# Taking PE's fill products out of a four-layer kernel, all but the first fourteen

## The chip, the cores and the metric

The kernel runs on one core of one Trainium2 chip. The metric is device time in microseconds for one launch, the median of several runs. Within the core, PE (TensorE) does matrix products, DVE (VectorE), ACT (ScalarE) and POOL (GpSimd) do the rest, and SP issues most of the DMAs. PE's weight loads have a row of their own, PEld. The engines run side by side and meet through semaphores only.

## The reference

The input x has 2 batches of 512 tokens with 128 features, the context 2 batches of 77 rows. Four layers follow one another, each on the normalised x and each added to x:

```python
x = x + _L0_xattn_ref(_layernorm(x), ctx, ctx, Wq, Wk, Wv, Wo)       # 16 heads of 8
x = x + _L0_ffn_ref(_layernorm(x), W1, W2, Wr)                       # 8 experts of 512, gates of the top 2
x = x + _L1_xattn_ref(_layernorm(x), ctx, mask, rms, q_w, kv_w, o)   # 4 heads of 32, rope, mask
x = x + _L1_ffn_ref(_layernorm(x), W, Wp, bp, sim, temp, Wd, Wu)     # base + one of four low-rank terms
return x
```

All of it is computed in 32-bit floats; the fill products are no part of it.

## The kernel before

The 1024 tokens are 8 tiles of 128. The first attention works on a batch (4 tiles) at a time, the three layers behind it on quarters of 2 tiles. Each engine has one program, written out by hand in one order; a step starts when it is its turn on its engine and its semaphores have been raised. There is no planner.

PE's program (the block that begins at L952) goes in three parts.

- **Front.** Keys of the first attention (L1140), transposes of the first batch's normalised x (`transposes_first`, L958), queries (`q_proj`, L1000), the same for the second batch, between them `nat_first` (L1014), scores for the row maxima. `max_rows(0)` (L1035) turns the maxima into rows for the scores' contraction; ACT and DVE copy them into `Qaug` (`m_rows`, `m_rows_odd`, L570), and `scores(0, u)` (L1065) follows, each for one exponential of ACT (`exps`, L356). `v_proj` (L1046), `nat_second` (L1028), `weighted_values` (L1077) and `sums` (L1082) lie between them.
- **Middle.** The loop over `UNITS` = 64 units: each has `down(u)` (L1238) and `up(u + 4)` (L1223, L1224, L1227) of the expert layer, and at fixed places steps of the two last layers for quarters that are done.
- **Tail.** The last quarter's attention and two quarters' last layer, L1390 to L1416. In order: `transposes(2, 3)` (L985), `q1_proj(3)` (L1249), `transposes(3, 2)`, `nat1(3)` (L1259, L1261), `projections(2)` (L1306), `turn(3, t)` (L1267), `last_values` (L1284), `gated_down_rows(2)` (L1312), `last_out1` (L1290), `last_product(2)` (L1325), `transposes(3, 3)`, `projections(3)`, `base_product(3)` (L1318), `gated_down_rows(3)`, `last_product(3)`. DVE's tail alternates with it: `rotate` (L748), `subtract_max` (L757, L758), `lengths` (L798), `choose_one` (ends in L818), `last_normalise` (L774, L775), `residual1` (L518), `finish` (L851). `lengths(3)` comes behind `finish(2)` in DVE's program, and `residual1(3)` waits for both `last_out1(0)` and `last_out1(1)`.

Between these steps stand fill products. `idle_turns(n, bank)` (L989) issues n products of a zeroed tile `warm` with itself, 128 by 512, into a PSUM bank that is free at that time; `keep_clock(n, bank)` (L1328) does the same with the identity and the first expert's weights. Neither waits for a semaphore or raises one, and their output is overwritten before anything reads that bank.

Of the kernel before, what the change touches and what calls it, by code (L numbers as in the profile page):

```python
# [54 lines left out]
def fused_layers(nc, x, ctx_nat, ctx_t, ctx_4, mask, c0, w0, c1, w1, up_w, down_w, out):  # L55
# [9 lines left out]
    with ExitStack() as ctx:  # L65
# [887 lines left out]
        def _(pe):  # L953
            def transposes_first(b):

                pe.wait_ge(z0_ok[b], 1)
                for t in range(NT):
                    last = nc.tensor.transpose(PS[:, 0, t * P:(t + 1) * P], Z[:, b * NT + t, :], ident)  # L958
                last.then_inc(zt0_ps[b], 1)

            def transposes(layer, q):

                if layer == 1:
                    pe.wait_ge(z_ok[q], 1)
                elif layer == 2:
                    pe.wait_ge(y_used, E * (q + 1))
                else:
                    pe.wait_ge(x_ok[q], 2)
                bank = (TURN1, TURN2, TURN3)[layer - 1][q]
                if layer == 1 and q == 1:  # L970
                    pe.wait_ge(lg_read, 1)
                if layer == 1 and q == 0:
                    pe.wait_ge(m_even, 4)
                    pe.wait_ge(m_odd, 4)
                if layer == 2 and q == 0:
                    pe.wait_ge(z_hi[2], 1)
                    pe.wait_ge(zt_ok[2], 1)
                if layer == 2 and 1 <= q < 3:
                    pe.wait_ge(ont1_ok, q)
                if layer == 3 and 1 <= q < 3:  # L980
                    pe.wait_ge(x_ok[q - 1], 3)
                if layer == 3 and q == 0:
                    pe.wait_ge(lg_read, 3)
                for t in range(TQ):
                    last = nc.tensor.transpose(PS[:, bank, t * P:(t + 1) * P], (Z if layer == 1 else X)[:, q * TQ + t, :], ident)  # L985
                last.then_inc(zt_ps[q], 1)


            def idle_turns(n, bank):  # L989

                for _ in range(n):
                    nc.tensor.matmul(PS[:, bank, :], warm[:, 0:P], warm[:, :], start=True, stop=True)  # L992

            def q_proj(b, g):
                pe.wait_ge(zt0_ok[b], 1)
                if b:
                    pe.wait_ge(q_ok[0], g + 1)
                    if g == 3:
                        pe.wait_ge(q_raw, 1)
                nc.tensor.matmul(PS[0:96, QBANK[b][g], :], W0s[:, W0["q"]][:, 96 * g:96 * g + 96],  # L1000
                                 ZT[:, tokens(b)], start=True, stop=True).then_inc(q_ps[b], 1)
# [29 lines left out]
            def max_rows(b):  # L1031
                pe.wait_ge(m_cat, b + 1)
                pe.wait_ge(idr_ok, 1)
                for t in range(NT):
                    last = nc.tensor.matmul(PS[:, 4, t * P:(t + 1) * P], mcat[:, b, t, :], identr[:, :], start=True, stop=True)  # L1035
                last.then_inc(m_ps, 1)
# [13 lines left out]
            def scores(b, u):  # L1050

                n, j, gp = UH * b + u, u // 2, u % 2
                if n == 0:
                    pe.wait_ge(v_ok, 1)
                if n == 1:
                    pe.wait_ge(q_ok[1], G0)
                if u == 0:
                    pe.wait_ge(kones, b + 1)
                if u < 2:
                    pe.wait_ge(m_even, 2 * b + u + 1)  # L1060
                    pe.wait_ge(m_odd, 2 * b + u + 1)
                if n >= 2:
                    pe.wait_ge(exp_ok, n - 1)
                for g in (2 * gp, 2 * gp + 1):
                    last = nc.tensor.matmul(PS[0:BK, 2 * (n % 2) + g % 2, :], Kaug[:, b, g, KB[j]:KB[j] + BK],  # L1065
                                            Qaug[:, b, g, :], start=True, stop=True)
                last.then_inc(sc_ps, 1)
# [74 lines left out]
                if g % 2:  # L1142
                    last.then_inc(k_ps, 1)
            pe.wait_ge(ld_id, 16)
            idle_turns(2, 5)
            transposes_first(0)
            idle_turns(3, 5)
            pe.wait_ge(ld_wq, 16)
            for g in range(G0):
                q_proj(0, g)  # L1150
            idle_turns(2, 5)
            transposes_first(1)
            nat_first(0)
            nat_first(1)
# [9 lines left out]
            q_proj(1, 3)  # L1164
            nat_first(7)
            pe.wait_ge(v_ok, 1)
            idle_turns(4, 0)
            max_rows(0)
            idle_turns(4, 0)
            scores(0, 0)  # L1170
            scores(0, 1)
            v_proj(1)
# [69 lines left out]
            def q1_proj(q):  # L1242

                pe.wait_ge(zt_ok[q], 2)
                pe.wait_ge(wm_ok, 1)
                if 1 <= q < 3:
                    pe.wait_ge(x_ok[q - 1], 2)
                for n, name in enumerate(("q", "qrot")):
                    last = nc.tensor.matmul(PS[:, QK[q], n * SQ:(n + 1) * SQ], W1s[:, W1[name]], ZT[:, columns_of(q)], start=True, stop=True)  # L1249
                last.then_inc(q1_ps, 1)  # L1250

            def nat1(q):
                pe.wait_ge(q1_rot, q + 1)
                pe.wait_ge(fill_ok, 1)
                pe.wait_ge(kb_ok, 1)
                b = q // 2
                for t in range(TQ):
                    to = PS[:, NAT1[q][t], 0:H1 * KC]
                    nc.tensor.matmul(to, Qr[:, 0, t * P:(t + 1) * P], Kb[:, b, :, :].rearrange("p i k -> p (i k)"), start=True, stop=False)  # L1259

                    nc.tensor.matmul(to, onesr[:, :], fill[:, b, :], start=False, stop=True).then_inc(nat1_ps, 1)  # L1261

            def turn(q, t):

                pe.wait_ge(exp1_ok, TQ * q + t + 1)
                for h in range(H1):
                    last = nc.tensor.transpose(PS[0:KC, NAT1[q][t], h * P:(h + 1) * P], Pn1[:, t, h * KC:(h + 1) * KC], ident)  # L1267
                last.then_inc(tr1_ps, 1)
# [10 lines left out]
            def last_values(t):  # L1279

                pe.wait_ge(pt1_ok, TQ * 3 + t + 1)
                for column in range(2):
                    for h in range(H1):
                        last = nc.tensor.matmul(PS[HD1 * h:HD1 * (h + 1), LASTPV[t], column * SQ + t * P:column * SQ + (t + 1) * P],  # L1284
                                                (V1[:, 1, :], ones1[:, :])[column], PT1[:, h, t * P:(t + 1) * P], start=True, stop=True)
                last.then_inc(pv1_ok, 1)

            def last_out1(t):
                pe.wait_ge(ont1_ok, 3 + t + 1)
                nc.tensor.matmul(PS[:, OUT1[3], t * P:(t + 1) * P], OnT1[:, t * P:(t + 1) * P], W1s[:, W1["o"]], start=True, stop=True).then_inc(proj1_ps, 1)  # L1290
# [7 lines left out]
            def projections(q):  # L1298

                pe.wait_ge(zt_ok[q], 3)  # L1300
                pe.wait_ge(g_ok, 1)
                w, at, cols = PROJ + RSUM + E1, SQ, W1["pd"]
                if q < NQ - 1:
                    w, at, cols = w + D, 0, slice(W1["pd"].start, W1["base"].stop)
                for t in range(TQ):
                    last = nc.tensor.matmul(PS[:, PD[q], at + t * w:at + (t + 1) * w], ZT[:, q * SQ + t * P:q * SQ + (t + 1) * P], W1s[:, cols], start=True, stop=True)  # L1306
                last.then_inc(pd_ps, 1)

            def gated_down_rows(q):
                pe.wait_ge(gd_ok, q + 1)  # L1310
                for t in range(TQ):
                    last = nc.tensor.transpose(PS[0:RSUM, GD[q], t * P:(t + 1) * P], dn[:, q * TQ + t, :], ident)  # L1312
                last.then_inc(gd_ps, 1)
# [14 lines left out]
            def keep_clock(n, bank=4):  # L1328
                for _ in range(n):
                    nc.tensor.matmul(PS[:, bank, :], identr[:, :], W1hi[:, 0, :], start=True, stop=True)  # L1330
# [58 lines left out]
                        last_product(m - 2)  # L1389
            pe.wait_ge(y_used, NQ * E - 2)  # L1390
            transposes(2, 3)
            keep_clock(2)
            q1_proj(3)
            transposes(3, 2)
            keep_clock(4)
            nat1(3)
            projections(2)
            keep_clock(4)
            turn(3, 0)
            turn(3, 1)  # L1400
            keep_clock(2)
            last_values(0)
            last_values(1)
            gated_down_rows(2)
            keep_clock(8)
            last_out1(0)
            last_out1(1)
            last_product(2)
            keep_clock(2)
            transposes(3, 3)  # L1410
            keep_clock(2)
            projections(3)
            base_product(3)
            keep_clock(6, 1)
            gated_down_rows(3)
            last_product(3)  # L1416

# [81 lines left out]
```

## Time and profile before

| | us |
|---|---|
| median of 3 runs | 205.89 (205.83 to 205.98) |
| the profiled execution, its own time | 205.31 |
| its span in the profile | 203.5 |
| PE busy | 192.9 |
| DVE busy | 130.6 |
| ACT busy | 90.6 |
| POOL busy | 50.1 |

The profile is of one execution. Times in it count from the start of the span. A busy PE is a union of products that overlap in the array, so 0.39 us of one product is not 0.39 us until the next may start. "Idle before, released by" tells what ended an engine's idle time; for PE the weight load often carries the wait, since it is issued ahead of its product.

### The profile page before, as it was taken

To read this page: it belongs to the slowest core of one execution; us is meant where nothing else is said; L and a number is where in the kernel's file an instruction comes from. 1 tells how busy PE (TensorE), PEld (TensorE's weight loads), DVE (VectorE), ACT (ScalarE), POOL (GpSimd) and SP (SyncE) were. 2 spreads that over 40 slices of the span, in tenths; PEclk is the share of its full clock that TensorE was granted. 3 is DMA by queue.
4 is the path that set the end of the run, shared out by engine and by line. 5 is a ranking of instruction groups with operands and counts; after the bars stand their busy time and mean duration, and the time that the engine had idled before them with its cause. 6 is when DMAs were issued, how large, how long until landed. Compare 5 with 4: busy or idle time off the path is not lost.

```text
span 203.5 us, 3832 instructions
## 1 busy us (share of the span) xinstructions
PE 192.9 (95%) x1441; PEld 160.3 (79%) x1441; DVE 130.6 (64%) x422; ACT 90.6 (44%) x150; POOL 50.1 (25%) x58
## 2 busy tenths in 40 slices
PE   7989999988999999999999999999999999999892
PEld 5645654333599999999999899999899999877661
DVE  2799766577897987746453561493381655378884
ACT  2275783773443424352358333339424238803301
POOL 4236897004990202410000020102011003011120
PEclk9999999999999999999999999999999999999999
DMA  5998014100000000000000000000000000000000
GB/s 158 377 386 350 2 55 103 52 0 3 0 0 5 0 0 5 2 3 0 0 3 0 0 3 0 0 0 5 26 3 0 2 3 0 26 0 3 2 26 26
DMA packets 4988, 8.27 MB, mean 41 GB/s; under 512 B 413, under 2 KB 3178, under 8 KB 4714
## 3 DMA queue, kind: packets, MB, share of 16 engines
q1 hardware_dynamic: 4394, 7.33, 10.1%
q10 hardware_dynamic: 576, 0.71, 1.2%
q8 instruction: 11, 0.18, 0.4%
q14 instruction: 7, 0.06, 0.1%
HBM read 7.51 MB, written 0.52 MB: 39 GB/s over the span
## 4 chain that ended last, share of the span: by engine, by line
PE 68%; DVE 5%; issue 1%; ACT 0%; DVEq 0%
PE PS L1238 28%; PE PS L1223 8%; PE PS L1224 7%; PE PS L1227 7%; PE PS L1259 2%; PE PS L1249 2%; PE PS L1330 2%; PE PS L1275 1%; PE PS L985 1%; PE PS L1325 1%; PE PS L1267 1%; PE PS L1306 1%; PE PS L1077 1%; DVE PTs L765 1%; PE PS L1082 1%
## 5 line engine op out<-in xcount | busy, mean ns | idle before, releaser
L395 ACT ACTIVATE H<-PS 128x512 f32<-128x512 f32 x64 | 38.1, 597 | 68.9 <-PE PS L1227 68.6
L1238 PE MATMUL PS<-W2s,H 128*128 128x128 f32 x512 | 68.0, 276 | 0.0
L1238 PEld LDWEIGHTS PS<-W2s,H 128*128 128x128 f32 x512 | 62.8, 191 | 1.9 <-ACT H L395 0.8
L1223 PE MATMUL PS<-Zhi,W1hi 128*128 128x256 f32 x128 | 41.2, 322 | 0.0
L1227 PE MATMUL PS<-Zlo,W1hi 128*128 128x256 f32 x128 | 36.0, 281 | 0.0
L1224 PE MATMUL PS<-Zhi,W1lo 128*128 128x256 f32 x128 | 36.0, 281 | 0.0
L235 POOL TENSOR_TENSOR rstd<-ve,mhalf 128x2 f32<-128x2 f32 x12 | 8.4, 699 | 93.2 <-DVE ve L489 93.2
L740 DVE SCALAR_TENSOR_TENSOR X<-PS,gate,X 128x128 f32<-128x128 f32 x64 | 19.5, 345 | 12.4 <-PE PS L1238 12.0
L1223 PEld LDWEIGHTS PS<-Zhi,W1hi 128*128 128x128 f32 x128 | 24.4, 190 | 1.1 <-issue 0.8
L1224 PEld LDWEIGHTS PS<-Zhi,W1lo 128*128 128x128 f32 x128 | 24.4, 190 | 0.0
L1227 PEld LDWEIGHTS PS<-Zlo,W1hi 128*128 128x128 f32 x128 | 24.1, 188 | 0.0
L356 ACT ACTIVATE PTs<-PS 103x1024 f32<-103x1024 f32 x12 | 11.9, 1023 | 5.7 <-PE PS L1065 5.7
L992 PE MATMUL PS<-warm 128*128 128x512 f32 x29 | 10.1, 488 | 1.5 <-DVE warm L658 1.5
L244 POOL TENSOR_TENSOR W1lo<-Wst,W1hi 128x512 fp32r<-128x512 f32 x8 | 10.7, 1340 | 0.6
L329 ACT ACTIVATE Qaug<-PS 96x512 fp32r<-96x512 f32 (+1 forms) x12 | 7.1, 592 | 6.6 <-PE PS L1000 4.6
L493 DVE TENSOR_SCALAR Z<-X,mv,rstd 128x128 f32<-128x128 f32 x16 | 7.9, 548 | 3.0 <-POOL rstd L235 1.8
L748 DVE TENSOR_TENSOR Qr<-PS,C1s 128x512 f32<-128x512 f32 x4 | 2.8, 692 | 10.7 <-PE PS L1249 10.7
L481 DVE BATCH_NORM_STATS2 stats<-X 128x6 f32<-128x128 f32 x32 | 7.5, 282 | 3.2 <-DMA X<-x 3.0
L329 ACT ACTIVATE ZT<-PS 128x256 f32<-128x256 f32 (+1 forms) x14 | 5.8, 413 | 8.0 <-PE PS L985 7.3
L556 DVE TENSOR_REDUCE negm<-PS 128x4 f32<-128x308 f32 x16 | 6.9, 473 | 3.5 <-PE PS L1028 3.1
L1330 PE MATMUL PS<-W1hi,identr 128*128 128x512 f32 x30 | 9.0, 419 | 0.0
L992 PEld LDWEIGHTS PS<-warm 128*128 128x128 f32 x29 | 6.4, 233 | 3.1 <-DVE warm L658 1.4
(179 smaller groups left out, 297.0 us busy)
## 6 DMA issues: line engine op xcount, KB each, us to landing
Wst<-up SPq DMA_DIRECT2D x8, 256.0 KB, 5.5
W2s<-down SPq DMA_DIRECT2D x2, 1024.0 KB, 11.8
C1s<-c SPq DMA_DIRECT2D x1, 749.0 KB, 7.9
W1s<-w SPq DMA_DIRECT2D x1, 583.0 KB, 9.2
X<-x SPq DMA_DIRECT2D x2, 256.0 KB, 5.0
out<-X SPq DMA_DIRECT2D x4, 128.0 KB, 1.8
C0s<-c ACTq DMA_DIRECT2D x1, 356.0 KB, 6.2
ctx<-ctx SPq DMA_DIRECT2D x1, 308.0 KB, 6.7
```

Of the source, the lines that this page charges most:

```text
L235: nc.gpsimd.tensor_tensor(rstd[:, quarter(q)], ve[:, quarter(q)], mhalf[:, quarter(q)], ALU.pow).then_inc(rstd_ok[q], 1)
L244: nc.gpsimd.tensor_tensor(W1lo[:, e, :], Wst[:, k, :], W1hi[:, e, :].bitcast(fp32), ALU.subtract).then_inc(w_up, 1)
L329: return nc.scalar.activation(to, source, ACT.Copy)
L356: nc.scalar.activation(PT[:, u, :, :], PS[0:BK, bank:bank + 2, :], ACT.Exp, scale=float(HD0) ** -0.5).then_inc(exp_ok, 1)
L395: nc.scalar.activation(H[:, u % NH, :], PS[:, u % 2, :], ACT.Silu).then_inc(silu_ok, 1)
L740: last = nc.vector.scalar_tensor_tensor(X[:, t, :], PS[:, 2 + n % NY, k * P:(k + 1) * P], gate[:, t, e:e + 1], X[:, t, :], ALU.mult, ALU.add)
L992: nc.tensor.matmul(PS[:, bank, :], warm[:, 0:P], warm[:, :], start=True, stop=True)
L1223: nc.tensor.matmul(to, hi, Zhi[:, columns_of(q)], start=(i == 0), stop=False)
L1224: nc.tensor.matmul(to, lo, Zhi[:, columns_of(q)], start=False, stop=False)
L1227: last = nc.tensor.matmul(to, hi, Zlo[:, columns_of(q)], start=False, stop=(i == 1))
L1238: last = nc.tensor.matmul(PS[:, 2 + n % NY, t * P:(t + 1) * P], H[:, u % NH, i * SQ + t * P:i * SQ + (t + 1) * P], W2s[:, e, 2 * pair + i, :],
L1330: nc.tensor.matmul(PS[:, bank, :], identr[:, :], W1hi[:, 0, :], start=True, stop=True)
```

## The change

The diff takes out five calls of `idle_turns` (15 products) behind the first one of 14, and all eight calls of `keep_clock` (30 products). The definition of `keep_clock` stays and is not called any more. Nothing else differs: no wait, no semaphore, no DMA and no order of steps.

```diff
             pe.wait_ge(ld_id, 16)
-            idle_turns(2, 5)
             transposes_first(0)
-            idle_turns(3, 5)
             pe.wait_ge(ld_wq, 16)
             for g in range(G0):
                 q_proj(0, g)
-            idle_turns(2, 5)
             transposes_first(1)
...
             pe.wait_ge(v_ok, 1)
-            idle_turns(4, 0)
             max_rows(0)
-            idle_turns(4, 0)
             scores(0, 0)
...
             transposes(2, 3)
-            keep_clock(2)
             q1_proj(3)
             transposes(3, 2)
-            keep_clock(4)
             nat1(3)
             projections(2)
-            keep_clock(4)
             turn(3, 0)
             turn(3, 1)
-            keep_clock(2)
             last_values(0)
             last_values(1)
             gated_down_rows(2)
-            keep_clock(8)
             last_out1(0)
             last_out1(1)
             last_product(2)
-            keep_clock(2)
             transposes(3, 3)
-            keep_clock(2)
             projections(3)
             base_product(3)
-            keep_clock(6, 1)
             gated_down_rows(3)
             last_product(3)
```

## Rows read from the trace of the kernel before

**Rows 1.** The page: PE's busy time; the chain that ended last, by line.

```profile
PE 192.9 (95%) x1441; PEld 160.3 (79%) x1441; DVE 130.6 (64%) x422; ACT 90.6 (44%) x150; POOL 50.1 (25%) x58
PE PS L1238 28%; PE PS L1223 8%; PE PS L1224 7%; PE PS L1227 7%; PE PS L1259 2%; PE PS L1249 2%; PE PS L1330 2%; PE PS L1275 1%; PE PS L985 1%; PE PS L1325 1%; PE PS L1267 1%; PE PS L1306 1%; PE PS L1077 1%; DVE PTs L765 1%; PE PS L1082 1%
```

**Rows 2.** The fills by line: duration in ns (min/median/max), first and last start, forms.

```profile
L992 PE MATMUL PS<-warm x29: 387/397/795, 1.5 to 25.0; 128*128 128x512 f32 x29
...
L1330 PE MATMUL PS<-W1hi,identr x30: 387/396/536, 181.4 to 197.7; 128*128 128x512 f32 x30
```

**Rows 3.** Busy us of each engine in three stretches, then granted clock, DMA share, GB/s.

```profile
core 0: us, PE busy (x) PEld busy (x) DVE busy (x) ACT busy (x) POOL busy (x), PEclk, DMA share, GB/s
22.30:25.20 2.90, 2.44 (x13) 1.57 (x11) 1.97 (x6) 1.73 (x4) 2.71 (x3) 1.00 0.01 3
42.00:46.00 4.00, 2.91 (x16) 1.53 (x12) 3.85 (x3) 3.26 (x4) 0.00 (x0) 1.00 0.00 0
...
203.00:203.50 0.50, 0.00 (x0) 0.00 (x0) 0.00 (x0) 0.00 (x0) 0.00 (x0) 0.60 0.00 0
```

**Rows 4.** Fills in order of time: start, us (of the x together), engine, line.

```profile
4.18 1.05 PE L992 MATMUL PS<-warm 128*128 128x512 f32 x2
...
4.61 0.87 PE L992 MATMUL PS<-warm 128*128 128x512 f32 x2
...
5.54 0.39 PE L992 MATMUL PS<-warm 128*128 128x512 f32 x1
...
22.18 0.63 PE L992 MATMUL PS<-warm 128*128 128x512 f32 x2
```

**Rows 5.** From 23.7 to 28.2 us in order of time, idle time and releaser in brackets.

```profile
23.74 0.66 PE L1035 MATMUL PS<-identr,mcat 128*128 128x128 f32 x4 [0.46 <-DVE mcat L565]
...
24.44 1.42 DVE L570 CAST Qaug<-PS 32x512 fp32r<-32x512 f32 x2 [0.75 <-PE PS L1035]
...
25.27 1.41 PE L1065 MATMUL PS<-Qaug,Kaug 128*103 128x512 f32 x4
...
26.52 0.81 PE L1046 MATMUL PS<-W0s,ctx 128*103 128x128 f32 x6
...
27.09 0.53 PE L1028 MATMUL PS<-Kaug,Qaug 96*128 96x308 f32 x2
...
27.46 0.63 PE L1065 MATMUL PS<-Qaug,Kaug 128*103 128x512 f32 x2
...
28.13 1.02 ACT L356 ACTIVATE PTs<-PS 103x1024 f32<-103x1024 f32 x1 [0.20 <-PE PS L1065]
```

**Rows 6.** Weight loads of the step behind a group of fills, in order of time.

```profile
9.69 0.24 PEld L1000 LDWEIGHTS PS<-ZT,W0s 128*96 128x96 f32 x2 [0.49 <-issue]
...
182.13 0.73 PEld L1249 LDWEIGHTS PS<-ZT,W1s 128*128 128x128 f32 x4 [0.44 <-ACT ZT L329]
```

**Rows 7.** DVE in the tail, in order of time.

```profile
190.55 0.95 DVE L774 RECIPROCAL PTs<-PS 128x128 f32<-128x128 f32 x1
...
192.72 0.29 DVE L775 TENSOR_TENSOR PTs<-PS,PTs 128x128 f32<-128x128 f32 x1
...
193.59 0.42 DVE L518 TENSOR_TENSOR X<-PS,X 128x256 f32<-128x256 f32 x1 [0.51 <-PE PS L1290]
...
195.51 0.61 DVE L851 SCALAR_TENSOR_TENSOR X<-PS,lw,X 128x128 f32<-128x128 f32 x2
...
196.25 0.41 DVE L798 SCALAR_TENSOR_TENSOR pj<-PS,rstd,W1s 128x32 f32<-128x32 f32 x2
```

**Rows 8.** PE in the tail, in order of time: a weight load, then two groups of products.

```profile
194.46 0.37 PEld L985 LDWEIGHTS PS<-C0s,X 128*128 128x128 f32 x2
...
199.01 0.39 PE L1312 MATMUL PS<-C0s,dn 128*32 128x128 f32 x2 [0.91 <-DVE dn L818]
...
199.86 0.71 PE L1325 MATMUL PS<-W1s,PTs 32*128 32x128 f32 x4 [0.46 <-ACT PTs L329]
```

**Rows 9.** The chain that ended last, in order of time: start, us, what.

```profile
182.13 1.15 PE PS L1249 x4
...
184.50 0.79 PE PS L1259 x2
...
191.08 1.85 PE PS L1330 x8
```

## The prediction, made before the changed kernel was run

> **What bounds the kernel now.** I read the page first: its chain by line [rows 1] lays the time on PE's products of the first feed-forward layer (L1238, L1223, L1224, L1227), which run without a hole from about 57 to 178 us. Nothing that this change takes out lies there. The fills lie in front (L992) and at the end (L1330), so two other stretches decide: 22 to 49 us, where attention makes the first tokens ready and PE is nearly always the engine waited for, and 178 to 201 us, the tail, where DVE goes through two quarters' last steps.
>
> Next, what a fill is and what it does to the clock. A fill lasts 0.39 us [rows 2]. The first ones start 0.43 us apart (4.18 to 4.61) and a pair takes 1.05 us; later a pair takes 0.63 us, so the second one adds 0.24 [rows 4]. That is the clock at its two levels, 1.2 and 2.4 GHz. The granted clock is given as 1.00 even for the slow ones, so its record starts late, and the pace of the fills is the better witness. PE filled without a pause from 1.5 us; the pace was still slow at 4.61 and quick at 5.54 [rows 2, 4]. The rise thus took 3.1 to 4.0 us of dense work, 3.6 as a middle. The one fall on record is at the end: a mean of 0.60 in 203.0 to 203.5 [rows 3], after PE had run, behind the last fills, only two small groups, 0.39 us at 199.01 and 0.71 us at 199.86 [rows 8], and then nothing. The emptiest stretch at full clock that I find without fills is 42 to 46 us, with PE busy 2.91 us of 4.00 [rows 3].
>
> **Part 1: the fills' own time.** The diff takes out 45 products in 13 groups: 15 in 5 groups in front, 30 in 8 groups at the end. No semaphore, DMA, wait or queue order changes, only PE's stream. Most groups lie ahead of an instruction that waits for another engine anyway. The pattern is the weight load of the next step: at 182.13 it sat idle 0.44 us until ACT's ZT, behind two fills [rows 6]. Eight groups end so or with a wait for DVE (in front those at 7.6, 12.8 and 22.2 us, at the end those ahead of L1249, L1259, L1284, L1306 and L1312). They are worth 0. The exceptions:
> - The three fills of 8.7 us: the weight load behind them at 9.69 follows 0.49 us of idleness [rows 6]. 0.
> - The four at 24.2 us: scores(0, 0) starts at 25.27 and needs DVE's first of two copies, half of 1.42 us after 24.44, so 25.15 [rows 5]. At most 0.1 us, and scores(0, 1) needs the second copy, 25.86, which does not move: 0 downstream.
> - The four ahead of turn(3, 0) make its output late, but that is used by L774 on DVE, which starts at 190.55 without idle time before it: DVE is the late one [rows 7]. 0.
> - The eight at 190.8: the chain of waits has them with 1.85 us [rows 9], the largest piece. But last_out1(1) needs DVE's L775, 192.72 plus 0.29, and residual1(3) (L518) needs both outputs [rows 7]. The first output would be early and the second not. 0.
> - The two ahead of transposes(3, 3): X is written by 193.59 + 0.42 = 194.01, the weight load comes at 194.46 [rows 7, 8]: 0.4 us earlier. What hangs on it, lengths(3) (L798 at 196.25), stands on DVE behind L851, which ends at 195.51 + 0.61 = 196.12 [rows 7]. So 0.1 us is left.
>
> Sum of part 1: -0.1 us, between 0 and -0.2.
>
> **Part 2: the clock in front.** Without the eight fills of 22.2 and 24.2 us PE has, from 22.3 to 25.2, only max_rows(0), 0.66 us at 23.74 [rows 5], where it was busy 2.44 of 2.90 us [rows 3]. No row shows such a stretch in mid-kernel; the cost lies between 0 and the whole of one slow episode. The nearest rows are the end (1.10 us of work in some four, then a fall) and 42 to 46 us (2.91 in 4.00, no fall); 0.66 in 2.9 is nearer to the first. So I take it that the clock falls, at about 25.4 us, and comes back after 3.6 us of dense work, at 29.0, as at the start.
>
> What PE does then: the first pair of scores starts at 25.27, the second ends at 25.27 + 1.41 = 26.68; a pair lasts 0.63, so the second starts at 26.05. Then v_proj(1), two products of nat_second, and scores(0, 2), which ends at 27.46 + 0.63 = 28.09; ACT's exponential at 28.13 waited for that last one [rows 5]. From 26.05 to 28.09 PE is fed by its own order alone. At the slow pace (0.43 for 0.24, a factor of 1.8) it has done (29.0 - 26.05) / 1.8 = 1.64 us of this by 29.0, and the other 0.40 runs at full pace: scores(0, 2) ends at 29.4, 1.3 us late. Some is given back where PE's next steps waited on DVE, a few tenths; the rest is passed on, since through 49 us the chain from scores to the softmax sums to the norm crosses PE at each step, and behind it PE is full. I take +1.2 us; bounds 0 and +1.8 (3.6 us of which half is lost).
>
> The Trainium skill, "TensorE: Matmul & The Clock Gate", section Terms, puts the penalty of a throttled time at that time times the share of pulses withheld. By that rule the slow episode would cost 1.8 us, as an estimate, and the total would be 0.6 us more than mine; no run here shows which holds.
>
> **Part 3: the clock at the end.** Without the last six fills PE has nothing from the end of base_product(3) to L1312 at 199.01, which itself waits for DVE [rows 8]; from 190.7 on its work is thin anyhow. L1312 (0.39) and L1325 (0.71) are on the path, each with only DVE or ACT steps around it [rows 8]. A pair of fills takes 1.05 / 0.63 = 1.67 times as long slow as fast [rows 4]. If both groups run slow: 1.10 x 0.67 = +0.74; L1325 alone: +0.48. Bounds 0 and +1.1 (all doubled). I take +0.6, between the two.
>
> **The sum.** -0.1 + 1.2 + 0.6 = +1.7 us. The profiled execution took 205.31 us (span 203.5 and 1.8 around it), so 207.0 by its own time. It lies 0.58 below the median of the three timed runs, 205.89, and since the answer is a median I add to that: 207.6 us.
>
> **The rivals.**
> 1. The clock holds in front: the work left between 22 and 25 us, and right before and behind it, is enough. Then -0.1 us is all that front and tail give if the end holds too, 205.8; with the end slow it is +0.5, 206.4. This is the case that is not slower. For it: the level fell only once on record, late, after PE had stopped for good. It decides from whether L1065 and L1046 keep their spacing after 25.3 us.
> 2. The clock falls earlier in the tail as well. After 182 us the fills are 30 of PE's products, and three of the groups left are 128-wide transposes. Then q1_proj(3) (1.15) and nat1(3) (0.79), both on the chain [rows 9], cost 1.94 x 0.67 = +1.3 more: 208.9. Against it: the real steps from 182 to 190 are dense. The Trainium skill, same page, section "Part 4: PE-mode transpose", says that transposes do not count as busy the way products do, which speaks for this rival; no row of the kernel before can show it.
> 3. The chain's own account is right: L1330 has 2% of it [rows 1], some 4 us, and all of that comes back: 201.9. Against it stand the DVE rows of part 1 [rows 7].
> That the change does not do what it says is no rival: it deletes calls whose output nothing reads.
>
> **How the numbers follow.** Forecast (front and end fall) 48%, its own range 206.9 to 208.3; rival 1 34%; rival 2 13%; rival 3 5%. The range takes in rival 1 from 205.7 and part of rival 2: 205.7 to 208.6, leaving out rival 3, the upper half of rival 2 and a little of rival 1's low side. About 0.2%, 0.4 us, is what a measurement can tell from no change. Slower (above 206.3): the forecast, rival 2, and a quarter of rival 1, 0.69. Same: the bulk of rival 1, 0.23. Faster: rival 3 and a small tail of rival 1, 0.08.
>
> **What would show it.** In the changed kernel: a granted clock of 0.50 from about 25.5 for three to four us, products of L1065 spaced 0.43, the exponential at 28.13 about 1.3 later, the start of up(0) about 1.2 later; DVE's chain of the tail unchanged in length but for slow products, L1325 near 1.2 us instead of 0.71, lengths(3) at most 0.1 us earlier relative to residual1(3). A clock of 1.00 throughout the front makes part 2 wrong; a fall that lasts more than one episode, or falls before 22 us, makes it too small.

## The result

| | us |
|---|---|
| before, same chip, 4 runs | 205.94 (205.83 to 206.60) |
| changed, 4 runs | 207.76 (207.57 to 208.93) |
| ratio | 1.0097, 95% interval 1.0069 to 1.0124 |
| the changed kernel's profiled execution, its own time | 207.61 |
| its span | 205.8 |

The kernel became slower by 1.8 us; the forecast was 1.7. The profile shows that the sum was met by other terms than mine, and a second set of runs (below) gave 208.70 beside 205.98, 2.7 us. Single executions of one kernel lie up to 4.6 us apart, mostly by how often their clock fell, and the ratios leave out those over 1.5% above the fastest, so single times and mean clocks are given below as well.

The page of the changed kernel, PE's busy time (compare [rows 1]) and the granted clock in 40 slices of 5.1 us, a digit each:

```profile
PE 187.2 (91%) x1396; PEld 155.7 (76%) x1396; DVE 130.7 (63%) x422; ACT 90.4 (44%) x150; POOL 50.0 (24%) x58
...
PEclk9999999999999999999999999999999999999655
```

PE is busy 5.7 us less, and the kernel takes longer. By its record the clock is full until the last three slices (the record misses a slow start, see below). Busy time by stretch, from the same trace, the granted clock in the third column from the end (compare [rows 3]):

```profile
22.80:25.80 3.00, 0.70 (x6) 0.56 (x5) 2.05 (x6) 1.81 (x4) 2.78 (x3) 1.00 0.01 3
25.80:29.00 3.20, 3.17 (x16) 1.98 (x16) 1.53 (x4) 2.63 (x4) 2.97 (x4) 1.00 0.01 1
...
191.00:191.60 0.60, 0.36 (x2) 0.11 (x2) 0.60 (x2) 0.00 (x0) 0.00 (x0) 1.00 0.00 0
191.60:195.00 3.40, 2.21 (x8) 1.65 (x8) 2.49 (x7) 0.58 (x2) 0.00 (x0) 0.50 0.00 0
195.00:198.00 3.00, 2.53 (x11) 1.90 (x11) 2.00 (x12) 0.38 (x1) 0.69 (x1) 0.50 0.02 6
198.00:202.00 4.00, 1.69 (x7) 0.91 (x7) 3.39 (x20) 0.58 (x2) 0.70 (x1) 0.50 0.10 28
202.00:205.80 3.80, 0.87 (x4) 0.57 (x3) 0.61 (x2) 0.00 (x0) 0.00 (x0) 0.50 0.11 35
```

In this execution the front keeps its clock: PE did 0.70 us of work in three, and the products behind it ran at full pace. The tail loses it at 191.6 us and never gets it back. PE and DVE in the tail, in order of time (L1285, L1301, L1307 and L1320 are the former L1290, L1306, L1312 and L1325):

```profile
192.43 0.80 PE L1285 MATMUL PS<-W1s,PTs 128*128 128x128 f32 x2 [0.80 <-DVE PTs L775]
...
193.28 0.29 DVE L775 TENSOR_TENSOR PTs<-PS,PTs 128x128 f32<-128x128 f32 x1
...
193.62 0.79 PE L1285 MATMUL PS<-W1s,PTs 128*128 128x128 f32 x2 [0.39 <-DVE PTs L775]
...
194.34 1.22 PE L1320 MATMUL PS<-W1s,PTs 32*128 32x128 f32 x4
194.45 0.42 DVE L518 TENSOR_TENSOR X<-PS,X 128x256 f32<-128x256 f32 x1 [0.81 <-PE PS L1285]
...
195.49 0.69 PE L985 MATMUL PS<-C0s,X 128*128 128x128 f32 x2
...
196.65 1.12 PE L1301 MATMUL PS<-W1s,ZT 128*128 128x68 f32 x4 [0.47 <-ACT ZT L329]
...
197.81 0.41 DVE L798 SCALAR_TENSOR_TENSOR pj<-PS,rstd,W1s 128x32 f32<-128x32 f32 x2 [0.82 <-PE PS L1301]
...
200.58 0.61 PE L1307 MATMUL PS<-C0s,dn 128*32 128x128 f32 x2 [1.85 <-DVE dn L818]
...
201.65 1.22 PE L1320 MATMUL PS<-W1s,PTs 32*128 32x128 f32 x4 [0.46 <-ACT PTs L329]
```

Set beside [rows 7, 8], the lag behind the kernel before grows like this: 0.56 us at L775 (192.72 to 193.28), 0.86 at L518, 1.56 at L798, 1.57 at L1307, 1.79 at the last L1320, and 0.51 more in that group itself, which lasts 1.22 us instead of 0.71. So the tail adds 0.30 + 0.70 + 0.01 + 0.22 + 0.51 = 1.74 us, all of it behind 192 us.

The first 0.56 us came before the change touches anything. PE in front, the leading 14 fills and the keys, in the changed kernel, then in the kernel before:

```profile
1.45 6.17 PE L992 MATMUL PS<-warm 128*128 128x512 f32 x14 [1.45 <-DVE warm L658]
7.46 1.21 PE L1140 MATMUL PS<-ctxT,W0s 128*96 128x154 f32 x8
...
1.45 5.18 PE L992 MATMUL PS<-warm 128*128 128x512 f32 x14 [1.45 <-DVE warm L658]
6.56 1.29 PE L1140 MATMUL PS<-ctxT,W0s 128*96 128x154 f32 x8
```

The same 14 fills took 5.18 us in the profile of the kernel before. In the changed kernel's the clock rose so late that they all ran at the slow pace, and the keys (7.46 for 6.56) started late with the rest behind them. That is no effect of the change: a second profile of the changed kernel (below) has these 14 in 5.02 us and the keys at 6.57. The moment at which the clock rises differs from execution to execution. For that reason I compare two profiles from here on by the time between the start of scores(0, 0) and that of the last group of L1325: before 199.86 - 25.27 = 174.59 us, changed 201.65 - 25.80 = 175.85.

### The profile page after: what moved, and what is told of

It reads as the page before. It is cut to its first block, busy times and chain, and to the rows that moved or that the text cites. A ratio compares the mean times of both kernels' runs of the same rounds, so it can differ in the third digit from the quotient of the medians.

```text
span 205.8 us, 3743 instructions
## 1 busy us (share of the span) xinstructions
PE 187.2 (91%) x1396; PEld 155.7 (76%) x1396; DVE 130.7 (63%) x422; ACT 90.4 (44%) x150; POOL 50.0 (24%) x58
## 4 chain that ended last, share of the span: by engine, by line
PE 67%; DVE 6%; issue 1%; ACT 1%; DVEq 0%
PE PS L1233 27%; PE PS L1218 8%; PE PS L1219 7%; PE PS L1222 7%; PE PS L1254 2%; PE PS L1244 2%; PE PS L1320 2%; PE PS L985 2%; PE PS L1270 1%; PE PS L1262 1%; PE PS L1301 1%; PE PS L1077 1%; DVE PTs L774 1%; DVE PTs L765 1%; PE PS L1082 1%
## 5 line engine op out<-in xcount | busy, mean ns | idle before, releaser
L1065 PE MATMUL PS<-Qaug,Kaug 128*103 128x512 f32 x24 | 7.7, 415 | 1.6 <-DVE Qaug L570 0.9
L578 DVE RECIPROCAL rsum<-PS 128x256 f32<-128x256 f32 x4 | 7.0, 1754 | 2.7 <-PE PS L1082 2.7
L242 POOL TENSOR_TENSOR W1hi<-Wst,one 128x512 fp32r<-128x512 f32 x8 | 8.4, 1051 | 1.3 <-POOL rstd L235 0.8
```

What stands on the lines that cost most here:

```text
L242: nc.gpsimd.tensor_tensor(W1hi[:, e, :], Wst[:, k, :], one[:, :].broadcast_to([P, F]), ALU.mult).then_inc(w_hi, 1)
```

## Experiments

All from the kernel before, if not said otherwise; the fills are no part of what is computed, so none of these changes the output. Each was run beside the kernel before on one chip; the first four, the next four and the last three shared its runs (medians 206.10, 205.98, 205.90). I list the executions by their mean clock, the granted clock averaged over the span, where they fall into groups. One stretch of 3.4 us at half pace takes 0.008 off the mean of a span of 205 us, the changed kernel's 14.2 us take 0.035 off; the executions of the kernel before lie between 0.992 and 1.000. Each set of executions has one trace, so for the others a fall is read from the mean alone, and where it lay is not shown.

### Front alone, all 15

```diff
-            idle_turns(2, 5)
             transposes_first(0)
-            idle_turns(3, 5)
...
-            idle_turns(2, 5)
...
-            idle_turns(4, 0)
             max_rows(0)
-            idle_turns(4, 0)
```

> The 15 fills in front alone are out, the 30 at the end stay. Theory A (the forecast's split): PE's quiet stretch around 22 to 25 us lets the clock fall, and about +1.2 us comes of it: 207.1. Theory B (formed on the trace of the changed kernel): the clock holds in front in most executions, and nothing is lost: 205.8 to 206.1; if an execution has it fall there, that one alone is about a us longer and shows a mean clock near 0.99 instead of 1.00.

Measured: median 207.93, 1.8 us above the kernel before, ratio 1.0059 (1.0031 to 1.0086). One execution of twelve at clock 0.994 took 205.97; five at 0.986 to 0.988 took 206.61 to 207.49; six at 0.975 to 0.978 took 208.37 to 210.61. The profiled one has two falls:

```profile
13.00:17.00 4.00, 2.11 (x10) 1.01 (x9) 3.90 (x9) 3.01 (x4) 2.43 (x2) 1.00 1.07 421
17.20:20.50 3.30, 3.30 (x11) 2.21 (x10) 1.90 (x3) 1.18 (x2) 0.97 (x1) 0.50 0.68 281
20.60:27.40 6.80, 5.02 (x22) 2.98 (x21) 5.11 (x9) 3.87 (x7) 5.03 (x4) 1.00 0.00 1
27.50:30.80 3.30, 2.88 (x10) 2.32 (x11) 0.96 (x2) 2.44 (x4) 3.13 (x3) 0.50 0.00 0
```

So theory B, which I had formed on one trace, is out: the clock does fall in front, by the mean clock in eleven of twelve executions here and twice in six of them. In the profiled one the second fall lies where the forecast had it. The first, at 17 us, I had not foreseen, and it cost more: from transposes_first(1) (L958, 15.50) to max_rows(0) (L1035, 26.41) it is 10.91 us, 1.69 more than before (14.52 to 23.74). From scores(0, 0) (27.92) to the last L1320 (203.63) it is 175.71 us, 1.12 more.

### The eight around max_rows(0) alone

```diff
-            idle_turns(4, 0)
             max_rows(0)
-            idle_turns(4, 0)
```

> The kernel before without the eight fills around max_rows(0) alone. If these hold the clock between 22 and 25 us, most executions show one fall at about 26 us that lasts some 3.4 us and costs 1.2: median 207.2, with some at 206.0 where it does not fall; no fall at 17 us, which is then due to the fills of 7.6 to 12.8 us. If the fall needs all 15 out, 206.1.

Measured: median 206.76, ratio 1.0036 (1.0013 to 1.0060). Three executions at 0.994 and 0.995 took 205.76 to 206.10 (mean 205.92); nine at 0.986 to 0.991 took 206.33 to 207.96 (mean 207.08). The profiled one is of the second kind. PE by stretch, and then PE in order of time, with a last line from the kernel before:

```profile
22.30:25.60 3.30, 1.06 (x7) 0.69 (x5) 2.33 (x6) 1.93 (x4) 3.02 (x4) 1.00 0.01 2
26.30:29.70 3.40, 3.36 (x13) 2.85 (x13) 0.59 (x2) 2.06 (x2) 3.17 (x3) 0.50 0.19 71
29.80:34.00 4.20, 4.20 (x25) 1.44 (x24) 3.20 (x9) 1.94 (x2) 3.89 (x5) 1.00 0.31 84
```

```profile
25.67 1.87 PE L1065 MATMUL PS<-Qaug,Kaug 128*103 128x512 f32 x4 [0.88 <-DVE Qaug L570]
27.33 1.48 PE L1046 MATMUL PS<-W0s,ctx 128*103 128x128 f32 x6
...
29.13 0.89 PE L1065 MATMUL PS<-Qaug,Kaug 128*103 128x512 f32 x2
...
30.28 0.63 PE L1065 MATMUL PS<-Qaug,Kaug 128*103 128x512 f32 x2
...
28.68 0.63 PE L1065 MATMUL PS<-Qaug,Kaug 128*103 128x512 f32 x2
```

From the start of scores(0, 0) to the end of scores(0, 2) it is 29.13 + 0.89 - 25.67 = 4.35 us, where [rows 5] give 27.46 + 0.63 - 25.27 = 2.82: 1.5 us late. The pair behind it starts 4.61 us after scores(0, 0), against 3.41 before (28.68 - 25.27): 1.2 us late, so 0.3 is given back at once. The rest goes through: scores(0, 0) to the last L1325 (201.49) takes 175.82 us, 1.23 more than before. The two groups of executions differ by 1.16 us. That is the forecast's part 2, mechanism and price: in the profiled execution by the trace, in nine of twelve by the mean clock.

### The seven of 7.6 to 12.8 us alone

```diff
-            idle_turns(2, 5)
             transposes_first(0)
-            idle_turns(3, 5)
...
-            idle_turns(2, 5)
             transposes_first(1)
```

> The kernel before without the seven fills of 7.6 to 12.8 us alone. In the kernel without all 15 front fills half of the executions had a mean clock near 0.978, which is two episodes, and the profile shows the first at 17.2 to 20.6 us. If these seven hold that one off, some executions fall there and cost about 1.3 us (207.3, clock near 0.987) and the rest stay at 206.0; median between. If the first fall needs the eight out as well, 206.0 throughout.

Measured: median 205.91, ratio 1.0000 (0.9974 to 1.0025). Eight executions at 0.994 and above took 205.16 to 206.15, the other four 206.97, 207.91, 208.40 and 209.53, at clocks of 0.976 to 0.989. The median does not see these seven fills, but a third of the executions has a clock that none of the 81 of the kernel before has. That the seven hold off the early fall is argued and not shown: the profiled execution had no fall, so where the others had theirs is not on a trace. For it speaks that with these seven in and the other eight out (above) no execution has the clock of two falls (lowest 0.986), while in the kernel without all 15 half of them do.

### Tail alone, all 30

```diff
-            keep_clock(2)
             q1_proj(3)
...
-            keep_clock(6, 1)
             gated_down_rows(3)
```

(all eight calls)

> The 30 fills at the end alone are out, the 15 in front stay. Theory A: about +0.5 to +0.6 us, 206.5. Theory B: the whole of the change's +1.8 us, 207.7, with the clock at 0.50 from about the time of last_values to the end and L1325 near 1.22 us.

Measured: median 207.55, ratio 1.0069 (1.0042 to 1.0095); all six executions at 0.966 to 0.975, 206.56 to 207.97. The tail loses in every one of them. PE by stretch, and the last group:

```profile
190.00:193.50 3.50, 1.48 (x20) 0.74 (x20) 3.26 (x11) 0.37 (x1) 0.00 (x0) 1.00 0.01 2
193.60:205.90 12.30, 6.46 (x22) 4.55 (x22) 6.61 (x35) 1.18 (x4) 1.39 (x2) 0.50 0.07 21
```

```profile
201.71 1.21 PE L1325 MATMUL PS<-W1s,PTs 32*128 32x128 f32 x4 [0.46 <-ACT PTs L329]
```

From scores(0, 0) (25.88) it is 175.83 us, as in the changed kernel (175.85), 1.24 more than before, and 0.5 more in the group itself: the 1.74 again. The medians say 1.45. Theory A's 0.5 to 0.6 is too little.

### Which of the tail's fills

The next four kernels split the tail. First the changed kernel (front out as well) with the eight ahead of last_out1 and the last six put back:

```diff
             gated_down_rows(2)
+            keep_clock(8)
             last_out1(0)
...
             base_product(3)
+            keep_clock(6, 1)
             gated_down_rows(3)
```

> As the changed kernel, but with the group of eight fills ahead of last_out1 and the group of six behind base_product(3) put back; the other sixteen at the end and the 15 in front stay out. If the loss comes from the two thinnest stretches of the tail (from last_values to last_product(2), and behind base_product(3)), these 14 products give nearly all of it back: 205.8 to 206.2. If every gap counts (the clock falls somewhere from 182 to 190 too, or falls in spite of the eight), 206.5 to 207.5.

Measured: median 206.82, ratio 1.0030 (1.0007 to 1.0052). Four executions at 0.995 and 0.996 took 205.66 to 206.14; six at 0.986 to 0.988 took 206.39 to 207.70 (mean 207.02, 1.14 more); two at 0.968 and 0.979 took 209. My expectation left the front out of account; the groups are the front's, and the first shows that these 14 give the tail back entirely. The one at 0.968 is lower than two falls in front make it (0.978), so whether its tail held is open.

Then the kernel before without the other 16 alone:

```diff
-            keep_clock(2)
             q1_proj(3)
             transposes(3, 2)
-            keep_clock(4)
...
-            keep_clock(4)
             turn(3, 0)
             turn(3, 1)
-            keep_clock(2)
...
             last_product(2)
-            keep_clock(2)
             transposes(3, 3)
-            keep_clock(2)
```

> The kernel before without the six small groups of the tail (16 products); the eight ahead of last_out1 and the last six stay, and so does the front. The fills' own time by the forecast's first part is 0.1 us, and the clock should hold: 205.9 to 206.1, the same as before within 0.2%. If the pieces of L1330 on the chain were time that comes back, these 16 would give 1 us or more: 205.0. If the small groups hold the clock up, 206.6 or more.

Measured: median 205.87, ratio 0.9998 (0.9982 to 1.0013): the same. The clock holds from 181 us on, though PE has 7.21 us of work in ten:

```profile
181.00:191.00 10.00, 7.21 (x63) 4.97 (x62) 8.41 (x35) 2.98 (x6) 2.09 (x3) 1.00 0.01 2
191.00:199.00 8.00, 6.42 (x34) 4.87 (x34) 6.95 (x30) 0.97 (x3) 1.39 (x2) 1.00 0.05 16
199.00:202.70 3.70, 1.10 (x6) 0.63 (x6) 2.23 (x11) 0.58 (x2) 0.00 (x0) 1.00 0.00 0
```

```profile
26.01 1.40 PE L1065 MATMUL PS<-Qaug,Kaug 128*103 128x512 f32 x4
...
200.42 0.71 PE L1325 MATMUL PS<-W1s,PTs 32*128 32x128 f32 x4 [0.46 <-ACT PTs L329]
```

From scores(0, 0) to the last L1325 it is 174.41 us, 0.18 less than before. That is the own time of 16 fills, among them the pieces that the chain of waits calls its own behind 194 us. Of rival 3 this leaves only the eight and the six.

The last six alone, and the eight alone:

```diff
-            keep_clock(6, 1)
             gated_down_rows(3)
```

> The kernel before without the last group of six alone. If the quiet stretch behind base_product(3) is enough for a fall before the last two groups of products, +0.5 to +0.75 us where it comes before L1312, +0.5 where only L1325 is hit, 0 where the fall comes too late; it differs between executions: median 206.4. If the clock holds, 206.1.

```diff
-            keep_clock(8)
             last_out1(0)
```

> The kernel before without the group of eight fills ahead of last_out1 alone. If the thin stretch from last_values to transposes(3, 3) makes the clock fall by itself, it falls at about 192 to 194 us in many executions and comes back with the two pairs of fills and the last six behind it: +0.3 to +0.9 us, a mean clock near 0.985. If it falls only when the groups behind are gone as well, 206.0.

Measured without the six: median 206.32, ratio 1.0012 (0.9994 to 1.0030), which is not told apart from no change. It has two groups, though: five executions at 0.992 to 0.994, 205.28 to 206.05, and seven at 0.986 to 0.990, 206.21 to 207.22. The profiled one is of the second group; the clock falls between the last two groups of PE:

```profile
196.00:200.30 4.30, 1.68 (x11) 1.08 (x10) 3.76 (x20) 0.56 (x3) 1.14 (x2) 1.00 0.10 30
200.40:204.60 4.20, 1.22 (x4) 0.92 (x4) 1.00 (x5) 0.00 (x1) 0.00 (x0) 0.50 0.10 31
```

```profile
199.60 0.39 PE L1312 MATMUL PS<-C0s,dn 128*32 128x128 f32 x2 [2.31 <-DVE dn L818]
200.46 1.22 PE L1325 MATMUL PS<-W1s,PTs 32*128 32x128 f32 x4 [0.46 <-ACT PTs L329]
```

L1312 is still at its old 0.39, L1325 at 1.22: +0.51, the smaller of part 3's two cases. The groups' means (205.72 and 206.67) lie 0.95 us apart, more than that; what the rest is stays open. The six have no own time on the path: L1312 comes 173.81 us after scores(0, 0) (25.79), 173.74 before.

Measured without the eight: median 206.85, ratio 1.0046 (1.0029 to 1.0063), 0.95 us and so just above what was expected. Its profiled execution, at 205.70, had no fall before 202 us, so where the others lost their time is not on a trace. It shows what the eight are worth without a fall:

```profile
25.65 1.41 PE L1065 MATMUL PS<-Qaug,Kaug 128*103 128x512 f32 x4
...
200.26 0.71 PE L1325 MATMUL PS<-W1s,PTs 32*128 32x128 f32 x4 [0.46 <-ACT PTs L329]
```

From scores(0, 0) to the last L1325 it is 174.61 us, 174.59 before: nothing, though the chain of waits gave them 1.85 us [rows 9]. That was rival 3's largest piece, and the rival is out with it.

Both out, the other 16 left in:

```diff
-            keep_clock(8)
             last_out1(0)
...
-            keep_clock(6, 1)
             gated_down_rows(3)
```

> The kernel before without the eight and the last six; the other sixteen of the tail stay. If the 14 hold the tail's clock, their loss is the tail's whole loss: +1.4 us as without all 30, 207.4. If the losses of the two groups only add (six: about +0.35; eight: about +0.5), 206.8 to 206.9.

Measured: median 208.39, ratio 1.0126 (1.0102 to 1.0150): 2.5 us, more than without all 30. One reason shows in its trace: once the clock is down, a fill costs time. PE in the tail:

```profile
193.53 1.01 PE L1325 MATMUL PS<-W1s,PTs 32*128 32x128 f32 x4
194.47 1.22 PE L1330 MATMUL PS<-W1hi,identr 128*128 128x512 f32 x2
195.49 0.63 PE L985 MATMUL PS<-C0s,X 128*128 128x128 f32 x2
195.77 1.20 PE L1330 MATMUL PS<-W1hi,identr 128*128 128x512 f32 x2
196.77 0.95 PE L1306 MATMUL PS<-W1s,ZT 128*128 128x68 f32 x4
```

From L1325 to L1306 it takes 3.24 us with the two pairs of fills, 2.31 in the changed kernel without them (194.34 to 196.65). By scores(0, 0) (25.31) to the last L1325 (201.60) it is 176.29 us, 0.46 more than without all 30. The rest of the difference between 208.39 and 207.55 stays open.

### The changed kernel again

> The changed kernel itself, in more executions. Theory C (front and tail each cost something, the front only in executions where the clock falls there): two groups of times, about 207.6 with a mean clock near 0.966 (no fall in front) and about 208.8 with one near 0.958 (one fall), the second at least as frequent as the first, since the kernel without the front fills alone had the fall in most executions; median 208 to 209. Theory B (front costs nothing, the tail all): one group at 207.7.

Measured: median 208.70, ratio 1.0122 (1.0086 to 1.0158). One execution at 0.968 took 207.28, four at 0.957 to 0.959 took 208.35 to 209.56, one at 0.950 took 210.71. Theory C holds: two groups, and the one with a fall in front is the larger. In the first comparison three of four had 0.965 or 0.966 (207.57 to 207.91) and one 0.959 (208.93). The profiled execution of this set has both falls:

```profile
25.30:28.60 3.30, 3.25 (x11) 2.69 (x12) 0.63 (x1) 2.35 (x3) 3.06 (x4) 0.50 0.09 19
192.60:206.70 14.10, 7.26 (x24) 5.05 (x24) 8.34 (x38) 1.49 (x5) 1.39 (x2) 0.50 0.06 19
```

```profile
25.35 2.00 PE L1065 MATMUL PS<-Qaug,Kaug 128*103 128x512 f32 x4 [0.88 <-DVE Qaug L570]
...
202.51 1.22 PE L1320 MATMUL PS<-W1s,PTs 32*128 32x128 f32 x4 [0.46 <-ACT PTs L329]
```

Its scores(0, 0) starts at 25.35, its last L1320 at 202.51: 177.16 us, 1.31 more than the other execution of the same kernel without the fall in front.

### Fewer leading fills

```diff
-            idle_turns(14, 5)
+            idle_turns(11, 5)
```

> The kernel before with 11 leading fills instead of 14. In the profile of the changed kernel the leading 14 ran at the slow pace to the end (14 x 0.43 us) and made the key products start at 7.46 instead of 6.56 us. If that is common, the median of the kernel before holds about 0.5 us of it and 11 fills give it back: 205.4. If the profile of the kernel before (quick pace from 5.1 us) is the common case, nothing changes: 205.9. If 11 are too few for the clock to rise before the keys, the keys run at half pace, +0.5 to +1.0: 206.5.

Measured: median 206.24, ratio 1.0023 (0.9997 to 1.0050), executions from 205.49 to 208.18: nothing gained, and the third case does occur. In the profiled execution (207.41) the keys ran at the slow pace:

```profile
7.58 2.37 PE L1140 MATMUL PS<-ctxT,W0s 128*96 128x154 f32 x8 [1.07 <-DMA W0s<-w]
```

It also shows one reason why times differ where the mean clock does not (0.999 here): the keys' weights landed at 7.58 us, in the profile of before by 6.56.

## Why the prediction was right or wrong, point by point

- **What bounds the kernel: right, but for the early front.** In the changed kernel's first profile no loss lies between the two stretches named: scores(0, 0) is 0.53 us late (25.80 for 25.27), and L775, 167 us on, 0.56. The fall at 17 us, with its 1.69 us, lies ahead of both; only the last sentence of the prediction allows for one.
- **Part 1, the fills' own time, -0.1 us: right as far as it was tried.** With the clock up, 16 of the tail's 30 gave 0.18 us by the path and 0.1 by the median, both within what a measurement here can tell from nothing; the eight and the six gave nothing by the path. In front, the changed kernel's first profile has scores(0, 0) 1.51 us behind max_rows(0) (24.29 to 25.80), 1.53 before. The DVE rows, not the chain of waits, told what the fills were worth.
- **Part 2, the clock in front, +1.2 us: mechanism and price right, the condition not a certainty.** Where the clock falls there it costs 1.16 (two groups of executions), 1.23 and 1.31 us (paths). The work was late by 1.5 us, not 1.3, and 0.3 came back. But the sum took the fall as given once the fills are out, and rival 1 took its absence as given; it is a matter of the single execution. The changed kernel's first profile has full clock throughout the front, and of its ten executions the mean clock points to a fall there in six; of all 34 executions without the 15 front fills, in 25. The fall at 17 us was missed, and with it the front alone costs 1.8 us by the median instead of 1.2.
- **Part 3, the clock at the end, +0.6 us: too small by 1.1.** The two last groups cost what was worked out: L1312 +0.22 and L1325 +0.51, together 0.73 for a stated 0.74. The step that failed is the sentence "from 190.7 on its work is thin anyhow", which was written and not priced: the fall came at 191.6, before the two last_out1 products. The second of them, last_product(2), transposes(3, 3) and projections(3) ran slow on the path, 0.30 + 0.70 us, and the clock did not return.
- **The rule on the penalty.** The Trainium skill, "TensorE: Matmul & The Clock Gate", section Terms, sets it at half of the throttled time at this level. By that rule, as estimates, an episode like 26.3 to 29.7 us would cost 1.7 us and the changed kernel's last 14.2 us 7.1. Measured were 1.2 and 1.74: there the rule is too high, since it counts slow time off the path, too, and the measurement decides. For the fall at 17 us, 1.69 us for 3.3 slow ones with PE busy throughout, it comes out.
- **Rival 2** had a fall earlier in the tail as 13% and put it ahead of q1_proj(3) and nat1(3). These ran at full clock in the changed kernel too (q1_proj(3) 1.13 us). The right place was between its and mine. Of its three 128-wide transposes one, at 181.25, stands ahead of 182 us.
- **The sum** of 1.7 beside a measured 1.8 is thus partly luck: in that comparison most executions had the tail's 1.74 and nothing in front. With a fall in front it is near 3.0 by the terms, and the second set's 2.7 is a mixture; its 208.70 lies just above the range's end of 208.6.
- **Rivals 1 and 3.** The front does hold in some executions, but the tail never did, so the times of rival 1, 205.8 and 206.4, did not occur in the changed kernel, whose shortest execution took 207.28. Rival 3 is out.

## What to carry to other kernels

A filler on an engine that waits anyway costs nothing and is not worth its share of the chain of waits; what it is worth is the clock of the real work behind it, so price each group by the real work on the path while the clock would be down (3.4 us in front, 14 in the tail, here). Whether the clock falls depends on the execution: look at the mean clock of every execution, not at one profile, and expect groups of times; here one trace of the changed kernel would have cleared the front fills, whose absence cost some 1.2 us or more in most executions. Not every gap needs filling: 14 products at the two thinnest stretches held the tail, and 16 others did nothing.

## What the runs showed of the hardware that was not expected

- The clock fell while PE still had work: in the kernel without the tail's fills with PE busy 1.48 of 3.50 us, in front with 1.06 of 3.30. It held in front with 0.70 of 3.00 in the changed kernel's first profile, and in the kernel without the 16 small fills through 199.0 to 202.7 us with 1.10 of work. The same quiet stretch brought a fall in some executions and none in others; by what rule is left open.
- Once down, it stayed down for 14 us in the changed kernel's tail, though PE's rows are busy 2.53 of 3.00 us in 195 to 198. A slow PE is busy longer for the same work (1.22 us for 0.71), so such a row was no sign here that the clock would return.
- The first rise differs too: the same 14 leading fills took 4.80 to 6.17 us in the profiles of these kernels, which by itself moved the keys by 0.9 us in a kernel of 206 (6.56 to 7.46).
